# Scores mirrored below the diagonal: transposed in 32 by 32 blocks by VectorE, and put in place by stores with runs of 128 bytes

### What is the reference?

```python
def L0(x, adj, weight, bias, node_w, edge_w):
    node_att = softmax(x @ node_w, axis=0)
    h = x @ edge_w
    e = h @ h.T                                # 4096 x 4096, symmetric
    edge_att = softmax(where(adj > 0, e, -9e15), axis=1)
    return adj * (node_att * edge_att) @ (x @ weight) + bias

h = maximum(layernorm(x), 0);  x = x + L0(h, ...)
h = maximum(layernorm(x), 0);  x = x + relu((adj @ h) @ weight1)
```

### What does the change do?

For super rows 0 to 3 VectorE transposes a moved chunk straight from its PSUM bank, right behind the mask, into one of three SBUF buffers. Its transposition acts on each 32x32 block by itself. The store of a chunk becomes four DMAs, one for each group of 32 partitions, which write every row of a block (32 floats, 128 bytes) to where it belongs; all of them stand in SyncE's program where the row's scores are made. The raw copy, TensorE's transposes and the copy out are gone for these rows. Super rows 4 and 5 and onward keep the old way.

```diff
+STREAMED_TO = 3
+BLOCK = 32
+STREAM_DMAS = P // BLOCK
...
+def streamed(i):
+    return i // SUPER <= STREAMED_TO
...
 def moved_slot(m):
+    if m < streamed_total():
+        return m % 3
     return m % 2 if MOVED + 1 not in SLOTS[moved_at(m) // SUPER] else 0
...
+        streams = [scoresT_sb[:, 0].rearrange("p b n -> p (b n)"), scoresT_sb[:, 1].rearrange("p b n -> p (b n)"), raw]
...
             def store_scoresT(i, c):
                 m = moved(i, c)
-                sp.wait_ge(scoresT_made, m + 1)
                 b = moved_blocks(i, c)[0]
+                if streamed(i):
+                    sp.wait_ge(streamed_made, m + 1)
+                    to = scores_dram[c * BPC + b:(c + 1) * BPC, :, i * P:(i + 1) * P].rearrange(
+                        "t (k q) (a r) -> a q (t k) r", q=BLOCK, r=BLOCK)
+                    for a in range(STREAM_DMAS):
+                        sp.dma_start(to[a], streams[moved_slot(m)][a * BLOCK:(a + 1) * BLOCK, b * P:CW].rearrange(
+                            "q (k r) -> q k r", r=BLOCK)).then_inc(streamed_out[moved_slot(m)], 16)
+                    return
+                sp.wait_ge(scoresT_made, m - streamed_total() + 1)
...
-                for c in range(3 if i in (1, 2) else first_moved(i), CHUNKS - 2):
+                for c in range(BPC if i in (1, 2) else first_moved(i), CHUNKS if streamed(i) else CHUNKS - 2):
                     store_scoresT(i, c)
...
                                                1.0, -3.0e38, ALU.add, ALU.max, chunk_max[:, c:c + 1]).then_inc(masked, 1)
+                if streamed(i) and is_moved(i, c):
+                    stream_scores(i, c)
+
+            def stream_scores(i, c):
+                m = moved(i, c)
+                a = moved_blocks(i, c)[0] * P
+                wait_from(dve, streamed_out[moved_slot(m)], moved_before(m) * STREAM_DMAS * 16)
+                nc.vector.transpose(out=streams[moved_slot(m)][:, a:CW],
+                                    in_=score_ps[computed(i, c) % SCORE_BANKS][:, a:CW]).then_inc(streamed_made, 1)
...
-                    if is_moved(r, k):
-                        pe.wait_ge(raw_made, moved(r, k) + 1)
+                    if is_moved(r, k) and streamed(r):
+                        pe.wait_ge(streamed_made, moved(r, k) + 1)
+                    elif is_moved(r, k):
+                        pe.wait_ge(raw_made, moved(r, k) - streamed_total() + 1)
...
-                    if c - 2 >= first_moved(i):
+                    if c - 2 >= first_moved(i) and not streamed(i):
                         transpose_scores(i, c - 2)
```

More of the change, by code:

```diff
@@ L69, in computed_at, with streamed_total @@
     return i, n + i // SUPER
+def streamed(i):
+    return i // SUPER <= STREAMED_TO
+def streamed_total():
+    return moved((STREAMED_TO + 1) * SUPER, first_moved((STREAMED_TO + 1) * SUPER))
 def mirrored(i):
@@ L110, in moved_before @@
 def moved_before(m):
-    return sum(moved_slot(k) == moved_slot(m) for k in range(m))
+    n = streamed_total()
+    return sum(moved_slot(k) == moved_slot(m) for k in range(0 if m < n else n, m))
 PASSED = 2
@@ L323, in build_program @@
         scoresT_out = [sem("scoresT_out0"), sem("scoresT_out1")]
+        streamed_made = sem("streamed_made")
+        streamed_out = [sem(f"streamed_out{k}") for k in range(3)]
         max_step = sem("max_step")
@@ L421, in _, with wait_stored @@
             load_adj(2)
+            def wait_stored(r, c):
+                m = moved(r, c)
+                if streamed(r):
+                    sp.wait_ge(streamed_out[moved_slot(m)], (moved_before(m) + 1) * STREAM_DMAS * 16)
+                else:
+                    sp.wait_ge(scoresT_out[moved_slot(m)], (moved_before(m) + 1) * 16)
             def load_scores(i, c):
@@ L426, in load_scores @@
                     for r in range(c * SUPER, (c + 1) * SUPER):
-                        m = moved(r, i // SUPER)
-                        sp.wait_ge(scoresT_out[moved_slot(m)], (moved_before(m) + 1) * 16)
+                        wait_stored(r, i // SUPER)
                 sp.wait_ge(pT_lo_made, (i - 1) * CHUNKS + c + 1)
@@ L435, in load_mirror @@
                 for r in range(c * SUPER, i):
-                    m = moved(r, c)
-                    sp.wait_ge(scoresT_out[moved_slot(m)], (moved_before(m) + 1) * 16)
+                    wait_stored(r, c)
                 sp.wait_ge(pT_lo_made, (i - 1) * CHUNKS + c + 1)
@@ L485, in step @@
                     transpose_probs(i, c)
-                    if c == 0 and first_moved(i) < CHUNKS - 1:
+                    if c == 0 and first_moved(i) < CHUNKS - 1 and not streamed(i):
                         store_scoresT(i, CHUNKS - 2)
-                    if c == (4 if i else 2) and first_moved(i) < CHUNKS:
+                    if c == 4 and first_moved(i) < CHUNKS and not streamed(i):
                         store_scoresT(i, CHUNKS - 1)
@@ L491, in step @@
                         transpose_h1(i - 2)
[L492 to L495, removed]
+                    if i == 0 and 1 <= c < 1 + BPC:
+                        store_scoresT(1, c - 1)
+                    if i == 1 and c >= BPC:
+                        store_scoresT(2, c - BPC)
                     if i + 1 < EARLY and c in (3, 5, 7):
@@ L692, in raw_of @@
                 m = moved(i, c)
+                m -= streamed_total()
+                if m == 0:
+                    for k in range(3):
+                        act.wait_ge(streamed_out[k], sum(moved_slot(n) == k for n in range(streamed_total())) * STREAM_DMAS * 16)
                 wait_from(act, scoresT_done, m)
@@ L699, in copy_scoresT @@
                 m = moved(i, c)
-                act.wait_ge(scoresT_done, m + 1)
+                act.wait_ge(scoresT_done, m - streamed_total() + 1)
                 wait_from(act, scoresT_out[moved_slot(m)], moved_before(m) * 16)
@@ L712, in stage_free @@
                     if slot == RAW:
-                        act.wait_ge(scoresT_done, moved_total())
+                        act.wait_ge(scoresT_done, moved_total() - streamed_total())
                     if slot in (MOVED, MOVED + 1):
                         act.wait_ge(scoresT_out[slot - MOVED],
-                                    16 * sum(moved_slot(m) == slot - MOVED for m in range(moved(row, first_moved(row)))))
+                                    16 * sum(moved_slot(m) == slot - MOVED for m in range(streamed_total(), moved(row, first_moved(row)))))
                 elif before[1] == "h1":
@@ L742, in step @@
                 R = i // SUPER
-                for c in range((first_moved(i), BPC + 1, BPC)[i if i < 3 else 0], CHUNKS):
-                    if c < CHUNKS - 1:
+                for c in range(first_moved(i), CHUNKS):
+                    if c < CHUNKS - 1 and not streamed(i):
                         raw_of(i, c)
-                    if first_moved(i) < c < CHUNKS - 1:
+                    if first_moved(i) < c < CHUNKS - 1 and not streamed(i):
                         copy_scoresT(i, c - 1)
@@ L756, in step @@
                 exp_part(i, 2)
-                if first_moved(i) < CHUNKS:
+                if first_moved(i) < CHUNKS and not streamed(i):
                     raw_of(i, CHUNKS - 1)
@@ L761, in step @@
                 p_hi_of(i, 0)
-                if first_moved(i) < CHUNKS - 1:
+                if first_moved(i) < CHUNKS - 1 and not streamed(i):
                     copy_scoresT(i, CHUNKS - 2)
@@ L769, in step @@
                     cast_adj(i + 1, 0)
-                if i == 0:
-                    raw_of(1, 0)
                 p_hi_of(i, 2)
[L773 to L777, removed]
                 p_hi_of(i, 3)
-                if i == 0:
-                    raw_of(1, 2)
-                    copy_scoresT(1, 1)
                 if 0 < i < TILES - 1:
@@ L784, in step @@
                 p_hi_of(i, 4)
-                if i and first_moved(i) < CHUNKS:
+                if first_moved(i) < CHUNKS and not streamed(i):
                     copy_scoresT(i, CHUNKS - 1)
-                if i == 0:
-                    raw_of(1, 3)
-                    copy_scoresT(1, 2)
                 if i >= 3:
                     y_hi_of(i - 3)
-                if i == 1:
-                    raw_of(2, 0)
                 p_hi_of(i, 5)
-                if i == 1:
-                    raw_of(2, 1)
-                    copy_scoresT(2, 0)
                 if i >= 2:
@@ L800, in step @@
                 p_hi_of(i, 6)
-                if i == 1:
-                    raw_of(2, 2)
-                    copy_scoresT(2, 1)
                 if i + 1 < TILES:
@@ L806, in step @@
                 p_hi_of(i, 7)
[L807 to L812, removed]
                 if i + 1 < TILES:
@@ L1305, in transpose_scores @@
                 m = moved(i, c)
-                pe.wait_ge(raw_made, m + 1)
-                wait_from(pe, scoresT_made, m - 1)
+                pe.wait_ge(raw_made, m - streamed_total() + 1)
+                wait_from(pe, scoresT_made, m - streamed_total() - 1)
```

(8 more changed lines are left out.)

### What does the profiler show before the change?

How to read it: one execution, slowest core, us unless ns; L and a number is a source line. 1 busy time by engine, 2 the same in 40 slices (tenths; PEclk the granted TensorE clock), 3 DMA queues, 4 the chain that set the end, 5 groups by cost and what they waited for, 6 DMA issues and landing times.

```text
span 1795.4 us, 23426 instructions
## 1 busy us (share of the span) xinstructions
PE 1767.3 (98%) x8522; PEld 841.3 (47%) x8522; DVE 986.6 (55%) x2106; ACT 722.7 (40%) x1133; POOL 70.7 (4%) x80
## 2 busy tenths in 40 slices
PE   6999999999999999999999999999899999999999
PEld 3444455445544444444444444444344444444444
DVE  7776466566566666766666667776751333330000
ACT  3333555444445554546446454554421222230000
POOL 1000000000000000000000000000000000000000
PEclk9999999999999999999999999999999999999999
DMA  5434299877777789997998999999989999999300
GB/s 199 99 78 111 75 223 223 206 181 187 186 187 186 197 209 214 225 223 194 216 219 198 237 220 221 235 241 223 248 178 270 300 319 319 311 314 223 88 18 24
DMA packets 596316, 360.07 MB, mean 201 GB/s; under 512 B 470768, under 2 KB 535024, under 8 KB 583920
## 3 DMA queue, kind: packets, MB, share of 16 engines
q1 hardware_dynamic: 596208, 358.69, 79.9%
HBM read 161.22 MB, written 82.05 MB: 135 GB/s over the span
## 4 chain that ended last, share of the span: by engine, by line
PE 83%; DVE 6%; issue 4%; ACT 3%; SPq 2%; DMA 2%; POOL 0%; DVEq 0%; ACTq 0%; POOLq 0%
PE banks L1241 29%; PE banks L1325 26%; PE banks L1375 25%; PE banks L1247 3%; ACT probs L687 2%; SPq L448 1%; DMA probs<-scores_scratch 1%; DVE probs L1049 1%; DVE shared L864 1%; DVE probs L1040 1%; DMA x_sb<-in_x 1%; ACT shared L727 0%; DVE shared L1010 0%; DVE scoresT_sb L864 0%; DVE gT_lo L864 0%
## 5 line engine op out<-in xcount | busy, mean ns | idle before, releaser
L1325 PE MATMUL banks<-s_hi,arena 128*128 128x512 f16 x2048 | 627.4, 379 | 0.0
L1325 PE MATMUL banks<-s_lo,arena 128*128 128x512 f16 x1024 | 388.1, 379 | 0.0
L1325 PEld LDWEIGHTS banks<-s_hi,arena 128*128 128x128 f16 x2048 | 200.3, 98 | 233.4 <-issue 0.2
L864 DVE SCALAR_TENSOR_TENSOR shared<-probs,shared 128x512 f16<-128x512 f32 x236 | 163.9, 698 | 92.9 <-ACT shared L727 92.8
L1241 PE MATMUL banks<-gT_hi,gT_lo 128*128 128x512 f16 (+1 forms) x576 | 209.7, 366 | 0.0
L1241 PE MATMUL banks<-gT_lo,gT_hi 128*128 128x512 f16 (+1 forms) x576 | 209.7, 366 | 0.0
L1241 PE MATMUL banks<-gT_hi 128*128 128x512 f16 (+1 forms) x576 | 209.4, 366 | 0.0
L1049 DVE TENSOR_TENSOR probs<-probs,arena 128x512 f32<-128x512 f32 x256 | 175.8, 687 | 42.2 <-ACT probs L687 41.8
L727 ACT ACTIVATE shared<-probs 128x512 f16<-128x512 f32 x236 | 145.4, 628 | 124.8 <-DMA arena<-shared 109.6
L1375 PE MATMUL banks<-gT_hi,arena 128*128 128x512 f16 x512 | 194.0, 379 | 0.0
L1375 PE MATMUL banks<-gT_lo,arena 128*128 128x512 f16 x512 | 194.0, 379 | 0.0
(11 more groups left out here) (99 smaller groups left out, 1660.6 us busy)
## 6 DMA issues: line engine op xcount, KB each, us to landing
arena<-in_adj SPq DMA_DIRECT2D x64, 1024.0 KB, 6.3
s_lo<-in_adj SPq DMA_DIRECT2D x32, 1024.0 KB, 9.6
scores_scratch<-scoresT_sb SPq DMA_DIRECT2D x112, 256.0 KB, 2.7
probs<-scores_scratch SPq DMA_DIRECT2D x112, 256.0 KB, 3.6
adj_scratch<-shared SPq DMA_DIRECT2D x64, 256.0 KB, 5.7
adj_scratch<-shared SPq DMA_DIRECT2D x32, 512.0 KB, 5.0
x_sb<-in_x SPq DMA_DIRECT2D x32, 256.0 KB, 3.4
x_scratch<-x_sb SPq DMA_DIRECT2D x32, 256.0 KB, 5.9
```

The lines of the kernel that those rows point to most:

```text
L864: nc.vector.scalar_tensor_tensor(out=to, in0=src, scalar=scale, in1=hi, op0=ALU.mult, op1=ALU.subtract).then_inc(made, 1)
L1325: last = nc.tensor.matmul(att_ps[i % 2], pT[:, c, h, b, :], s[:, j, :], start=(j == 0 and m == 0), stop=(j == TILES - 1 and m == 2))
```

### What were the times without the change?

| | before |
|---|---|
| time of the profiled execution | 1797.18 us |
| span of its profile | 1795.4 us |
| TensorE (PE) busy | 1767.3 us, 98% |
| VectorE (DVE) busy | 986.6 us, 55% |
| ScalarE (ACT) busy | 722.7 us, 40% |
| DMA, share of 16 engines | 79.9% |
| VectorE's mask of a chunk from PSUM, 128x512 f32 (L1040), 320 to 780 us | 61 of 690 ns |
| ScalarE's raw copy of a chunk (L695), 320 to 780 us | 59 of 595 ns |
| ScalarE's copy of a transposed chunk (L703), 320 to 780 us | 59 of 593 ns |
| issue of a store of moved scores on SyncE (L474) | 327 to 1544 ns, median 377 |
| such a store, 256 KB, from issue to landing | median 2.7 us |

### What happened to the run time?

New time over old: 1.0021, so close to no change.

The kernel takes 1802.83 us (median) instead of 1798.3: the ratio is 1.0021, with a 95% interval of 1.0013 to 1.0029. It is slower, by about 4 us, a fifth of one per cent. The ratio leaves out one of the 20 executions, which ran in a slow state (granted clock 0.558) and took 3079.81 us.

The account below looks back on a forecast made before the run. TensorE, busy without a gap from 240 to 860 us, was taken to set the time: 1798 us less 41 us of transposes plus 6 us of spill gave 1763 us, range 1752 to 1830 us.

Parts of the forecast that it names:

- 41 us leave TensorE's queue: TensorE, 240 to 860 us: the 376 blocks that leave are 94 sets of four f32 transposes at 0.44 us, 41 us saved.
- spill of 6 us: Some of the stores' DMA work spills into the attention's transposes and takes 6 us off the gain.
- VectorE's extra operation hides: One more VectorE operation per chunk, about 0.7 us, 70 us in 620 in which it has 220 free, should hide.
- the DMA engines get 113 us more to do: Stage's stores: 2048 runs at 16 ns take 2.1 us instead of 0.88, so 94 x 1.2 = 113 us more.
- The strongest way to the other side: 128-byte writes cost 27 ns; a store takes 3.5 us against 2.6, buffers fill, TensorE blocks: about 1842 us; slower 0.28.
- the stores fit in where they lie: While scores are made, one store in about 2.6 us of TensorE's time; four issues of about 0.4 us fit.
- Mostly idle: The DMA engines stood mostly idle where scores are made, so there is room for the stores there.

### Why was the prediction wrong?

**The main cause.** Placing the blocks by the store made the store of a chunk four DMAs with 2048 short runs, on an in-order queue that also feeds everything else, with only three buffers behind an in-order VectorE. A chunk takes 2.15 to 2.2 us of SyncE instead of about 0.38, and its store is complete later; VectorE then waits 65.5 us for free buffers, and TensorE stands idle for 26.4 us of the 620 between 240 and 860 us, where it had no idle time before, with VectorE as what it waits for. With one store in 512-byte runs for each chunk and six buffers, all else as changed, the kernel takes 1763.7 us (ratio 0.9817) instead of 1802.83. Each cure alone gives part: the cheap store alone 1779.07 us, the buffers alone 1788.06. So about two thirds are the store's form and one third is the buffers: with six of them VectorE waits for no store at all, and the delay only moves, to the attention's transposes that stand behind the stores in SyncE's program (ScalarE waits 98.4 us for them in the stage, instead of 65.7).

1802.83 us lies inside the range of 1752 to 1830 us that was predicted, but the forecast was a gain of 35 us, and the kernel became slower.

**That 41 us leave TensorE's queue: right.** The forecast took 94 sets of four f32 transposes at 0.44 us. The stage below runs from the maximum of row 0 to that of row 16. TensorE's work by the profiles, before, after, and with one long-run store and six buffers (length, busy time of TensorE, then of its weight loads, VectorE, ScalarE and GpSimd, granted clock, DMA share, GB/s):

```profile
212.89:842.40 629.51, 627.09 (x3152) 312.87 (x3150) 403.71 (x864) 319.69 (x538) 26.52 (x28) 1.00 0.82 202
...
210.37:845.88 635.51, 602.04 (x2799) 273.42 (x2797) 453.16 (x957) 227.80 (x351) 25.94 (x28) 0.98 0.90 199
...
210.42:804.52 594.10, 588.79 (x2799) 271.29 (x2797) 453.32 (x957) 228.13 (x351) 22.78 (x28) 1.00 0.87 213
```

353 of the 376 blocks lie in this stage. At the forecast's 0.11 us each they are 38.8 us, and with both obstacles gone TensorE is busy for 38.3 us less (627.09 to 588.79); the other 23 blocks, all of row 0, came ahead of the stage, which starts 2.5 us earlier without them. That this kernel takes 1763.7 us, just what had been forecast for the change itself, is partly luck: there is no spill of 6 us in it, but the stage has 2.9 us more of idle time than before and rows 16 to 31 take about 4 us longer.

**That VectorE's extra operation hides: right in size.** It was put at about 0.7 us for a chunk; a full one takes 712 ns in the trace, and with one long-run store and six buffers TensorE is busy for 619.12 of 620 us with it. But where it stands in VectorE's program is what made the stores matter to TensorE. Before, ScalarE waited for the stores, 8.7 us in the stage, and its copies stood between the stores and VectorE's masks; now VectorE waits itself.

**That the DMA engines get 113 us more to do: too high.** Over 240 to 860 us the share of the 16 engines goes from 0.82 to 0.91, 56 us. In a stretch with nothing but such stores (413 to 418 us after):

```profile
DMA packets 4748, 0.59 MB, mean 118 GB/s; under 512 B 4748, under 2 KB 4748, under 8 KB 4748
q1 hardware_dynamic: 4748, 0.59, 68.8%
```

4748 packets take 68.8% of 5 us x 16 engines: 11.6 ns for a packet of 128 bytes, where 16 was estimated, so a store is 1.5 us of all engines. The strongest way to the other side was that such a run costs as much as one of 512 bytes (27 ns), so that the buffers fill, VectorE blocks and TensorE stops behind it. That price did not come true, but the chain did, by another cause. The stretch moves only 118 GB/s while the engines are 31% idle: what sets its pace is SyncE. The Trainium skill, in "DMA: Bandwidth & Descriptors", section "Issuing engines are not separate DMA queues", calls the time to initiate a DMA usually small relative to the DMA itself. For one DMA this stretch agrees: 0.51 us to issue, 1.9 us until it has landed. For the pace it does not: a chunk has 2.15 us of issues for 1.5 us of the engines' work, and the measurement decides.

**The step that failed: that the stores fit in where they lie.** The forecast held that four issues of about 0.4 us fit into the 2.6 us of TensorE between two chunks, that the DMA engines stood mostly idle there, and that 6 us of spill would cover the rest. Two sizes, one reading and one omission:

- An issue takes 510 ns at the median and over 1 us while the DMA engines are full (4.43 us for four), not 0.4. Cutting the same 512-byte runs into four stores instead of one cost 12 us (1779.07 to 1788.54 us), cutting them to 128 bytes another 14 us.
- 2.15 us do fit into 2.6 us of TensorE, but only as a mean within a row's scores. SyncE begins the row late, since it is still at the transfers of the row before, and the DMA engines are still at the adjacency: in a row looked at, the first store was issued 3.7 us after its chunk was ready and landed 7.8 us after that. Three buffers hold 3 x 2.6 = 7.8 us of TensorE's pace, and this took 11.5. With the one long-run store SyncE was still 3.1 us late there. At the end of the row the stores stand ahead of the attention's transposes. SyncE's slack was spent: in the stage it waited 292 us for others before, and 110 after.
- "Mostly idle" was read from two stretches late in a row's scores, with the 16 engines at 17.5% and 25.4%. Early in a row's scores they are full in the kernel before as well. In the row whose first scores are masked at 394.3 us, the share from 400 to 403 us is

```profile
q1 hardware_dynamic: 1232, 1.05, 104.9%
```

- No coupling was priced. The stage would be 590.7 us without the 353 blocks' 38.8 us, and took 635.5 in the profiled execution: about 45 us where the forecast had 6.

**Where the 45 us are.** 31 us are TensorE standing idle (635.5 - 602.0 against 629.5 - 627.1 us before). Another 13 are its clock: the same 2799 matmuls keep it busy for 602.0 us, and for 588.8 where the clock stays at 1.00. In the two longest stalls, of 5.23 us (to 239.13) and 9.06 us (to 315.45), the granted clock drops. The stretches behind them:

```profile
239.00:246.00 7.00, 6.87 (x19) 2.52 (x20) 6.21 (x11) 1.06 (x1) 0.00 (x0) 0.56 1.02 250
...
311.00:321.00 10.00, 5.55 (x15) 2.09 (x16) 7.75 (x16) 3.06 (x4) 1.27 (x1) 0.54 0.90 215
```

A mean of 0.56 and 0.54 is most of the stretch at the lower of the two levels, 1.2 of 2.4 GHz. Before, the clock was 1.00 throughout, as it is with six buffers and the one store. The Trainium skill, in "TensorE: Matmul & The Clock Gate", section "Part 1: The HAM clock gate (the "warmup" mystery)", has a gate with just these two levels that follows how busy TensorE has been; this trace agrees, with 1.00 while it was fed and 0.56 and 0.54 after the two longest stalls.

**What stays open.** Whether the 14 us of the short runs come from the slightly longer issue on SyncE (510 against 447 ns) or from the longer time in the DMA engines; one store with all 2048 short runs was not tried. Nor is it shown how the two thirds that are the store's divide over SyncE's time and the load on the DMA engines: issuing the four stores from ScalarE, meant to tell, took 1842.43 us because ScalarE then had 20.6 us of issues in a row. And rows 16 to 31, which the change leaves alone, took 471.4 us against 464.5 in the profiled executions; the other kernels with the change have 465.3 to 469.0 there. This was not followed up.

### What carries over to other kernels?

Before you turn one DMA into four on an in-order queue, write down where that queue stands when the first of them is wanted, not only its mean load; the time until a buffer is free again is the queue's lateness plus four issues plus the landing, and the number of buffers has to cover it. Enough buffers are not enough by themselves, though: what stands behind the stores in the queue is late all the same. Look at the busiest stretch of the DMA engines beside the quietest before you call them idle. When work moves from an engine with slack to one that feeds the bottleneck, the waits that belong to it move too: VectorE took over the wait for the stores along with the transposition. If the gain is blocked, try the cheap form of the suspect (here a store that puts the data in the wrong place) and more buffers, alone and together: here 1802.83 us with neither, 1779.07 and 1788.06 with one, 1763.7 with both, four numbers that showed what no single trace did.

### What was not expected of the hardware?

- Packets of 128 bytes written to DRAM took 11.6 ns each of one DMA engine (413 to 418 us after the change), against 27 ns for those of 512 (497 to 502 us before): short runs lose bandwidth, but cost less than half as much apiece.
- The length of an issue on SyncE hardly depends on its runs: 447 ns (median) with 128 runs of 512 bytes, 510 ns with 512 runs of 128 bytes, and 366 ns with 512 runs of 512 bytes from all 128 partitions. ScalarE needs about the same time (531 ns), and in the 20.6 us of such issues that were looked at it did nothing else.
